# K's low parts and the outputs' parts on GpSimd, four PSUM banks for the blocks beside attention

### What is the reference?

```python
def attention(h, Wq, Wk, Wv, Wo):
    q, k, v = (split_heads(h @ W) for W in (Wq, Wk, Wv))           # 16 heads of 128
    near = abs(i - j) < 32
    mask = where(near | (i < 16) | (j < 16), 0, -inf)               # 1024 x 1024
    return merge(softmax(q @ k.T * 128 ** -0.5 + mask) @ v) @ Wo
def ffn(x, w1, b1, w2, b2):                                         # weights made ternary
    tern = lambda w: clip(round(w / max(mean(abs(w)), 1e-8)), -1, 1)
    return gelu(x @ tern(w1).T + b1) @ tern(w2).T + b2              # w + (tern(w) - w)
x = x + attention(layernorm(x), Wq, Wk, Wv, Wo)
x = x + ffn(x, w1, b1, w2, b2)
```

### Which lines change?

ScalarE copies each block of K and each half of a head's outputs from PSUM to an fp32 tile in SBUF (`kf`, `of`), besides K's own high part. GpSimd makes K's low part, and both parts of the outputs, from these tiles. The blocks beside attention go round four banks, the two of `pj` and the two `tp` banks. VectorE takes the largest weights of the coming head in step 5 of the phase before, where it was step 0, and the preparation of that head's scales stands two steps earlier; the last scales are taken in the last pair but one. The diff, without the lines that only replace `pj[:, bank, ...]` by `bk[bank]` or `i % 2` by `i % 4`:

```diff
         wsgn = sb("wsgn", [P, 3])
+        kf = sb("kf", [P, 2, 512])
+        of = sb("of", [P, 2, 512])
         m3 = sb("m3", [3, 2, 3])
...
         tp = [psum(f"tp{i}", [P, 512]) for i in range(2)]
+        bk = [pj[:, 0, :], pj[:, 1, :], tp[0][:, :], tp[1][:, :]]
         oo = [psum(f"oo{i}", [P, 512]) for i in range(2)]
...
+            def keylow(p, a, i):
+                pool.wait_ge(s_pjhi, blk(p, a, ORDER[a].index(f"K{i}")) + 1)
+                pool.sem_inc(s_due[1], 1)
+                w = k[:, 1 - a, :, i * 512:(i + 1) * 512]
+                nc.gpsimd.tensor_tensor(w[:, 1, :], kf[:, i, :], w[:, 0, :], ALU.subtract).then_inc(s_klo, 1)
+            def outputs(p, a, quad):
+                n = p * 4 + a * 2 + quad
+                pool.wait_ge(s_of, n + 1)
+                pool.sem_inc(s_due[1], 1)
+                lo = NG if quad == 0 else 0
+                o = ot[:, :, bass.ds(p * 2 + a, 1), quad * 512 + lo:(quad + 1) * 512].rearrange("p l a s -> p l (a s)")
+                nc.gpsimd.tensor_copy(o[:, 0, :], of[:, quad, lo:512]).then_inc(s_ohi, 1)
+                pool.wait_ge(s_ohi, n + 1)
+                pool.sem_inc(s_due[1], 1)
+                nc.gpsimd.tensor_tensor(o[:, 1, :], of[:, quad, lo:512], o[:, 0, :], ALU.subtract).then_inc(s_olo, 1)
+            def phase(p, a, work, projects=True):
+                if a == 1:
+                    globalnorm(p)
+                if projects:
+                    keylow(p, a, 0)
+                    keylow(p, a, 1)
+                if not (p is 0 and a == 0):
+                    outputs(p - 1 + a, 1 - a, 1)
+                work()
+                outputs(p, a, 0)
             firstvalues()
             split(1, 1, None)
-            with pool.Fori(0, LAST) as p:
-                split(p * 2 + 2, 0, blk(p, 0, 0))
-                globalnorm(p)
-                split(p * 2 + 3, 1, blk(p, 1, 0))
-            pool.wait_ge(s_womx, NPAIR + 4)
-            pool.wait_ge(s_wsp, NH)
-            outputweights(0)
-            outputweights(1)
-            globalnorm(LAST)
-            for i in range(2, WOP // 3):
-                outputweights(i)
+            def pair(p):
+                phase(p, 0, lambda: split(p * 2 + 2, 0, blk(p, 0, 0)))
+                phase(p, 1, lambda: split(p * 2 + 3, 1, blk(p, 1, 0)))
+            def firstoutputweights():
+                pool.wait_ge(s_womx, NPAIR + 4)
+                pool.wait_ge(s_wsp, NH)
+                outputweights(0)
+                outputweights(1)
+            def moreoutputweights():
+                for i in range(2, WOP // 3):
+                    outputweights(i)
+            pair(0)
+            with pool.Fori(1, LAST) as p:
+                pair(p)
+            phase(LAST, 0, firstoutputweights)
+            phase(LAST, 1, moreoutputweights, False)
+            outputs(LAST, 1, 1)
...
                 i = int(name[1]) if name[1].isdigit() else 0
-                src, scale = pj[:, bank, :], 1.0
+                src = bk[bank]
+                if name[0] == "K" and p is not None:
+                    if not (p is 0 and a == 1):
+                        act.wait_ge(s_klo, ks(p, 1 - a, i) - 1)
+                    nc.scalar.activation(kf[:, i, :], src, ACT.Copy).then_inc(s_kf, 1)
                 if name[0] in "KQ":
...
                 elif name[0] == "G":
-                    dst, src = ge[:, i * 512:(i + 1) * 512], pj[0:2 * GQ, bank, :]
+                    dst, src = ge[:, i * 512:(i + 1) * 512], bk[bank][0:2 * GQ, :]
                 elif name == "PT":
...
                     dst = ot[:, 0, bass.ds(p * 2, 2), 0:NG]
-                    src = pj[:, bank, 0:2 * NG].rearrange("p (a g) -> p a g", a=2)
+                    src = bk[bank][:, 0:2 * NG].rearrange("p (a g) -> p a g", a=2)
                 nc.scalar.activation(dst, src, ACT.Copy).then_inc(s_pjhi, 1)
...
-            def ohi(p, a, quad):
+            def outcopy(p, a, quad):
                 act.wait_ge(s_pv, unit(p, a, quad * 4 + 4) + 2)
+                if not (p is 0 and a == 0):
+                    act.wait_ge(s_olo, p * 4 + a * 2 + quad + 1)
                 lo = NG if quad == 0 else 0
-                nc.scalar.activation(ot[:, 0, bass.ds(p * 2 + a, 1), quad * 512 + lo:(quad + 1) * 512]
-                                     .rearrange("p a s -> p (a s)"), oo[quad][:, lo:512], ACT.Copy).then_inc(s_ohi, 1)
+                nc.scalar.activation(of[:, quad, lo:512], oo[quad][:, lo:512], ACT.Copy).then_inc(s_of, 1)
...
                                        ph[:, t % 4, 0, 0:KEYS], ALU.mult, ALU.subtract).then_inc(s_lo, 1)
-            def olo(p, a, quad):
-                dve.wait_ge(s_ohi, p * 4 + a * 2 + quad + 1)
-                lo = NG if quad == 0 else 0
-                o = ot[:, :, bass.ds(p * 2 + a, 1), quad * 512 + lo:(quad + 1) * 512].rearrange("p l a s -> p l (a s)")
-                V.tensor_tensor(o[:, 1, :], oo[quad][:, lo:512], o[:, 0, :], ALU.subtract).then_inc(s_olo, 1)
...
                         reciprocal(*((p, a, s + 1) if s + 1 < ST else (p + a, 1 - a, 0)))
-                    if s == 3:
+                    if s == 1:
                         prepares(2)
...
                         dve.wait_ge(s_sc, p * 2 + a + 2)
-                    if s in (2, 4):
+                    if s in (0, 2):
                         dve.wait_ge(s_s, unit(p, a, s + 2) + 1)
-                        prepares(0 if s == 2 else 4)
+                        prepares(0 if s == 0 else 4)
                     if s + 2 < ST or follows:
...
                         low(*((p, a, s + 1) if s + 1 < ST else (p + a, 1 - a, 0)))
-                    if s == 4:
+                    if s == 2:
                         prepares(5)
...
                     if s == 0:
-                        blocklo(p, a, 1, "Q1", a, n=blk(p, a, 0) - 1)
+                        blocklo(p, a, 3, "Q1", a, n=blk(p, a, 0) - 1)
                     for name in ended(beside[s - 1]) if s else ():
+                        if name[0] == "K":
+                            continue
                         blocklo(p, a, names.index(name), name, 1 - a)
-                    if s == 2:
+                    if s == 0:
                         prepares(1)
-                    if s == 0 and splits:
-                        largest(a, p * 48 + 96)
-                    if not splits and a == 0:
-                        if s == 0:
-                            lastscales("o")
-                        elif s == 1:
-                            lastscales("m")
+                    if s == 5 and follows and (p is not LAST - 1 or a == 0) and p is not LAST:
+                        largest(1 - a, (p + a) * 48 + 96)
+                    if p is LAST - 1 and a == 1 and s in (5, 7):
+                        if s == 5:
+                            dve.wait_ge(s_wo, 48)
+                        lastscales("o" if s == 5 else "m")
                     if follows and s == 0:
                         scorescale(1 - a, p * 2 + a + 1)
-                    if s == 4 + LAG:
-                        olo(p, a, 0)
-                    if s == LAG and not (p is 0 and a == 0):
-                        olo(p - 1 + a, 1 - a, 1)
                     if a == 0 and s == 3:
...
                                                ALU.mult).then_inc(s_gm, 1)
-                    if splits and a == 1 and s == 6:
+                    if splits and a == 1 and s == 4:
                         dve.wait_ge(s_wo, 48)
...
                         wolo(s)
-                if not follows:
-                    olo(p, 1, 1)
...
                 if i:
-                    blocklo(None, None, i, name, 0, n=i)
+                    blocklo(None, None, i % 2, name, 0, n=i)
             dve.wait_ge(s_sc, 1)
...
             low(0, 0, 0)
+            largest(0, 96)
...
             phase(0, 1, BESIDE[1], True, True)
-            with dve.Fori(1, LAST) as p:
+            with dve.Fori(1, LAST - 1) as p:
                 phase(p, 0, BESIDE[0], True, True)
                 phase(p, 1, BESIDE[1], True, True)
+            phase(LAST - 1, 0, BESIDE[0], True, True)
+            phase(LAST - 1, 1, BESIDE[1], True, True)
             phase(LAST, 0, BESIDE[0], False, True)
...
             def attend(p, a, t):
-                if t % 4 == 0:
-                    pe.wait_ge(s_olo, p * 4 + a * 2 + t // 4 + 1)
+                if t % 4 == 0 and not (p is 0 and a == 0):
+                    pe.wait_ge(s_of, p * 4 + a * 2 + t // 4 - 1)
                 pe.wait_ge(s_pt[t % 4], turned(p, a, t) + 16)
...
-                if i >= 2 and names[i - 2][0] == "V":
-                    pe.wait_ge(s_vlo, vs(p, a, i - 2) + 1)
-                elif i >= 2:
-                    pe.wait_ge(s_pjlo, others(p, a, i - 2, names) + 1)
-                elif i == 1:
-                    pe.wait_ge(s_pjlo, others(p, a, 0))
+                if i < 4 and p is 0 and a == 0:
+                    if i == 0:
+                        pe.wait_ge(s_vlo, 2)
+                    elif i == 1:
```

(70 more changed lines are left out.)

### What did one profiled run look like?

How to read it: one execution, slowest core, us unless ns; L and a number is a source line. 1 busy time by engine, 2 the same in 40 slices (tenths; PEclk the granted TensorE clock), 3 DMA queues, 4 the chain that set the end, 5 groups by cost and what they waited for, 6 DMA issues and landing times.

```text
span 428.7 us, 12761 instructions
## 1 busy us (share of the span) xinstructions
PE 352.2 (82%) x4307; PEld 260.7 (61%) x4307; DVE 328.8 (77%) x1039; ACT 235.1 (55%) x611; POOL 118.0 (28%) x99
## 2 busy tenths in 40 slices
PE   0787899699888898888789889879785499998797
PEld 0364576567555665756476566657554388895266
DVE  6958888868888897888889787888899617935872
ACT  1446676656676566766766675766665410043750
POOL 3140522414041405214140522334079200112000
PEclk9999999989998999999999999999995579999999
DMA  8414553634344243434344343433332350000002
GB/s 256 125 29 110 93 111 69 110 73 98 82 106 105 56 106 80 99 77 108 77 99 105 83 98 64 109 78 61 79 68 47 64 197 2 0 2 0 2 24 75
DMA packets 99147, 34.59 MB, mean 81 GB/s; under 512 B 77232, under 2 KB 98864, under 8 KB 99120
## 3 DMA queue, kind: packets, MB, share of 16 engines
q1 hardware_dynamic: 98304, 33.85, 34.9%
q10 hardware_dynamic: 816, 0.39, 0.3%
HBM read 11.67 MB, written 1.05 MB: 30 GB/s over the span
## 4 chain that ended last, share of the span: by engine, by line
PE 25%; issue 21%; ACT 20%; DVE 18%; SPq 8%; DMA 5%; DVEq 2%; ACTq 1%
PE pj L1259 10%; SPq L325 4%; ACT pr L499 4%; PE pj L1067 3%; PE oo L1312 3%; DMA pt<-ph 3%; ACT ot L513 2%; ACT k L491 2%; DVE ri L735 2%; ACT q L491 2%; ACT ph L507 2%; DMA wst<-in_L_attn_Wv_dram 2%; PE pj L1119 2%; PE pj L1060 2%; ACT v L491 2%
## 5 line engine op out<-in xcount | busy, mean ns | idle before, releaser
L507 ACT ACTIVATE ph<-pr,ri 128x208 f16<-128x208 f32 x128 | 59.8, 467 | 101.5 <-DVE ri L735 101.5
L1060 PE MATMUL pj<-xT,wsp 128*128 128x512 f16 x384 | 96.2, 387 | 15.7 <-DVE v L716 6.9
L740 DVE SCALAR_TENSOR_TENSOR ph<-pr,ri,ph 128x208 f16<-128x208 f32 x128 | 63.0, 492 | 18.8 <-ACT ph L507 17.5
L1084 PEld LDWEIGHTS ss<-k,q 128*128 128x128 f16 x1152 | 57.5, 99 | 23.7 <-DVE mn L726 10.2
L386 POOL TENSOR_TENSOR wsc<-wst,rw 128x768 f32<-128x768 f32 x15 | 22.0, 1468 | 165.7 <-DVE invv L673 165.7
L1084 PE MATMUL ss<-k,q 128*128 128x128 f16 (+2 forms) x1152 | 62.8, 197 | 4.4 <-DVE mn L726 2.9
L1060 PEld LDWEIGHTS pj<-xT,wsp 128*128 128x128 f16 x384 | 34.0, 99 | 52.9 <-issue 8.3
L726 DVE CUSTOM_DVE_ANT_0 ssc<-ss,mask,sc 128x208 f32<-128x208 f32 x128 | 53.9, 422 | 15.0 <-PE ss L1084 14.4
L499 ACT ACTIVATE pr<-ssc,mn 128x208 f32<-128x208 f32 x128 | 58.6, 458 | 6.0 <-DVE mn L726 5.4
L1098 PE MATMUL oo<-pt,v 128*128 128x128 f16 (+1 forms) x384 | 43.5, 223 | 15.0 <-DMA pt<-ph 14.7
L1067 PE MATMUL pj<-wsp,xT 128*128 128x128 f16 x768 | 50.7, 225 | 1.6 <-DVE gmn L703 1.5
(11 more groups left out here) (142 smaller groups left out, 551.8 us busy)
## 6 DMA issues: line engine op xcount, KB each, us to landing
wo_st<-in_L_attn_Wo_dram SPq DMA_DIRECT2D x1, 2048.0 KB, 11.4
vext<-v SPq DMA_DIRECT2D x32, 64.0 KB, 2.0
pt<-ph SPq DMA_TRANSPOSE x128, 2.4
wst<-in_L_attn_Wk_dram SPq DMA_DIRECT2D x15, 128.0 KB, 2.2
wst<-in_L_attn_Wq_dram SPq DMA_DIRECT2D x15, 128.0 KB, 2.2
wst<-in_L_attn_Wv_dram SPq DMA_DIRECT2D x15, 128.0 KB, 2.5
vext<-v SPq DMA_DIRECT2D x32, 48.0 KB, 2.0
x_sb<-_attn_hidden_states_dram SPq DMA_DIRECT2D x2, 512.0 KB, 5.3
```

The source lines that it names most:

```text
L507: nc.scalar.activation(ph[:, t % 4, 0, 0:KEYS], pr[:, t % 2, :], ACT.Copy, scale=ri[:, t % 2:t % 2 + 1]).then_inc(s_hi, 1)
L740: V.scalar_tensor_tensor(ph[:, t % 4, 1, 0:KEYS], pr[:, t % 2, :], ri[:, t % 2:t % 2 + 1], ph[:, t % 4, 0, 0:KEYS], ALU.mult, ALU.subtract ...
L1060: last = mm(pj[:, bank, :], wsp[:, a, lw, m, c, :], xT[:, c, lx, i * 512:(i + 1) * 512], start=n == 0, stop=n == len(passes) - 1)
L1084: last = mm(ss[t % 2][:, c:c + n], q[:, a, lq, c0:c0 + P], keys(lk), start=i == 0, stop=i == 2)
```

### What were the times without the change?

| what | us |
|---|---|
| median of 3 runs | 428.61 (427.45 to 429.2) |
| the profiled execution | 430.48, span 428.7 |
| busy TensorE, VectorE, ScalarE, GpSimd | 352.2, 328.8, 235.1, 118.0 |
| GpSimd's global rows, from one pair to the next | 169.21 to 207.06 |

### What happened to the run time?

Slower: a run takes 3.1% more time than it did.

The changed kernel takes 445.8 us (median of 4 executions, 439.22 to 447.22) where the kernel before takes 428.85 us. The ratio is 1.0314, with a 95% interval of 1.0195 to 1.0434: slower, by 2 to 4%. The interval of this ratio is some 5 us to either side.

A forecast was written before the change was run, and what follows sets the result against it. The loop over heads sets the end, bound by VectorE and ScalarE answering each other, with TensorE close behind. 1.0 us per head over fifteen heads plus about 1 us for output weights: 428.6 - 16 gives 412.5 us, range 401 to 426.

The forecast's parts named there:

- only changes their step: VectorE's largest weights, taken in another step: the move was given no cost or gain of its own.
- a low part of 0.70 us beside GpSimd: VectorE's low part of the probabilities: 0.70 us beside GpSimd instead of 0.44 us.
- four of eight per head at 1.0 us in all: VectorE, each head: half of the eight low parts meet GpSimd's work anew, costing 1.0 us.
- The strongest way to the other side: Every low part held up, K steps ScalarE-bound: 0.5 us per head more than removed, 436 us; chance of slower 0.10.
- VectorE's busy time: VectorE, each head: 2.75 us of work removed, 1.0 us lost beside GpSimd, a net 1.7 us less.
- ScalarE's extra work: ScalarE, each head: two more copies of 128x512 at 0.57 us each, 1.1 us in all, some showing on the path.
- GpSimd's: GpSimd, each head: six more operations, 6.8 us beside 5 us now, fitting into 18 us with a phase of slack.
- the forecast had 16: Whole kernel: 15 us over fifteen heads and about 1 us from output weights, taken from 428.6 us.
- not 1.0: Loop over heads: 1.0 us less per head on the path, 15 us over fifteen heads.
- The earlier output weights: Output weights that start earlier: about 1 us more gained.

### Why was the prediction wrong?

It forecast 412.5 us and a gain; the kernel took 445.8 us, a ratio of 1.0314 to the kernel before. Differences below are those of the ratios, at 428 us; medians are given where they differ.

**The main cause, which it passed over.** It said that moving the largest weights "only changes their step". That step of the argument failed. With the scales back in their old steps and the rest of the change kept, the kernel took 418.46 us, a ratio of 0.9762 to the kernel before and inside the forecast range; the new steps alone, put into the kernel before, made 444.43 us of 427.62. So the new steps of the scales cost 23.6 us in the changed kernel (27.3 by the medians), and they are the whole loss. With the largest weights early, and the preparation of the scales and TensorE's transposes in their old steps, 18 us of it were still there (436.42 us).

**How they cost: two ways that the traces show, and a third not separated.** First, the transposes of the largest values stand in front of the scores in TensorE's order, and in heads 0 and 14 the values come late: TensorE stops for 5.50 and 3.50 us, the granted clock falls to 0.62 and 0.58 on average in the 9 and 6 us around the stops, and each head takes 23.7 us for 17.5 and 19.5. The transposes are not all of it: with them in their old steps and the largest weights early, head 0 still took 20.6 us, as VectorE itself waits 2.77 us for the load. With heads 0 and 14 put back the kernel took 436.15 us, 4.9 us less (9.7 by the medians), which with the scatter of the changed kernel is hardly clear of noise. Second, VectorE's low part of the probabilities, an operation with two SBUF inputs, behaves as if it couldn't start while GpSimd works on such tiles: in the changed kernel 45 of the 128 took over 0.6 us, up to 1.72 and not 0.43, and every one of them ended 0.22 to 0.24 us after a GpSimd operation had ended. The new steps put those of steps 3 to 5 behind GpSimd's operations: they took 0.83, 1.30 and 0.97 us on average in heads 2 to 13, where they took 0.49, 0.43 and 0.68 us with the old steps and the same work on both engines. The mean over the kernel was 695 and 521 ns. With GpSimd's added operations cut to 16 elements, which leaves most of K's and of the outputs' low parts out, the changed kernel took 428.0 us (12.9 less; 17.8 by the medians), but the kernel with the old steps 414.92 us (2.7 less; 3.5 by the medians). Some 10 us of the 23.6 thus exist only where new steps and added GpSimd work meet, and 13 us without that work, in which head 0 has 5.7 us (23.2 against 17.5). How these 13 us divide among head 0's stop, VectorE's 0.94 us in a full step and the overlap with the split that was always there wasn't separated further. Third, the granted clock falls in the steady heads too: over heads 2 to 13 it is 0.96 in the changed kernel, 0.94 with only the largest weights early, and 0.97 with all old steps. No run parts what it adds from the waits that come with it.

The Trainium skill, "SBUF — State Buffer", in the section on SBUF's two separate sides, says that a VectorE operation with two SBUF inputs and a GpSimd operation that reads SBUF exclude each other, and that the one that starts first keeps the pair of ports for its whole instruction. The traces agree: one low part took 0.43 us where it started 0.20 us ahead of a subtraction of GpSimd (old steps), and 1.22 us where the same subtraction had started first (largest weights early).

**The price of the contention: right mechanism, wrong model.** The forecast saw a low part of 0.70 us beside GpSimd, 0.26 us longer than alone, and put four of eight per head at 1.0 us in all. It took one instance as a fixed surcharge where the trace had a wait: the length was 0.43 us, or as long as the rest of GpSimd's operation and up to 1.72, decided by which starts first. In the changed kernel the surcharge is 1.6 us per head (eight times the 203 ns between 695 and 492), with the old steps 0.2 us. The strongest way to the other side was named, GpSimd's work holding up every low part, and priced at 436 us; it had no term for the order of steps that makes it happen.

**What held.** VectorE's busy time with the old steps is 299.0 us for 328.8, 2.0 us less per head over fifteen heads (1.7 forecast). ScalarE's extra work is 13.5 us, 0.9 us per head (1.1 forecast). GpSimd's is 88 us, 5.9 us per head, and not 6.8: the subtraction took 1.16 us (1.2 forecast), but the copy 0.60 us (1.0 forecast). The Trainium skill, "GPSIMD Engine Reference", section 3.1, gives 2.6 cycles per element for two inputs, an estimated 1.1 us for 512 at 1.2 GHz, and the trace agrees with its 1.16.

**Sizes that were off even so.** With the old steps the kernel gained 10 us by the ratio, where the forecast had 16. Heads 2 to 13 take 0.6 us less each (19.4 to 18.8), not 1.0: in the steps with K's blocks VectorE now waits 0.98 and 0.83 us for ScalarE, which writes each block of K twice. Ahead of its reciprocals VectorE waits 27.9 us for ScalarE over that whole kernel, where the kernel before has 0.5 us. The earlier output weights brought nothing; from the last head's start to the end it is 109.1 us before and 109.3 us after.

### What carries over to other kernels?

Where VectorE and GpSimd both work on SBUF tiles, a step of the schedule is not a free label: with a reduction of 0.94 us taken three steps earlier the kernel lost 18 us. It decided, among other things, which of the two engines starts first in the steps behind it. Before work is moved, put the two timelines side by side over one period and look at each two-input VectorE operation and the GpSimd operation that will run there. And where a small matmul is moved ahead of the main ones in TensorE's order, look at the first and the last round of the loop, where its input comes from a load or from other code, and count the lowered clock that comes with the stop. A wait that grew between two kernels is no proof of cause: TensorE's for the transposed probabilities was 14.7 us before, 35.2 us in the changed kernel and 31.1 us in the one with the old steps, the fastest of the three.

### What did the runs show of the hardware?

- In the changed kernel a two-input VectorE operation on SBUF of 0.43 us took up to 1.72 us beside GpSimd, and even one of a single column (the score's scale) took 1.33 to 1.41 us in seven of sixteen cases, where 0.15 us is usual; VectorE's operations that read PSUM kept their time beside it (0.40 to 0.44 us for the scores, 0.68 us for a block).
- The price of the same added GpSimd work was 2.7 us with the old steps of the scales and 12.9 us with the new ones (ratios; 3.5 and 17.8 us by the medians), in kernels that differ in the order of VectorE's and TensorE's steps alone.
- Around a stop of TensorE of 3.5 us the granted clock was 0.58 on average over 6 us; behind it a block of six matmuls took 2.77 us and 1.74 us instead of 1.46 us.
